# A selective-scan image block on one core: the first softplus, product and scan chained tile by tile

**Profiler page.** How to read it: one execution, slowest core, us unless ns; L and a number is a source line. 1 busy time by engine, 2 the same in 40 slices (tenths; PEclk the granted TensorE clock), 3 DMA queues, 4 the chain that set the end, 5 groups by cost and what they waited for, 6 DMA issues and landing times.

```text
span 28303.8 us, 379548 instructions
## 1 busy us (share of the span) xinstructions
PE 24389.1 (86%) x77112; PEld 11777.3 (42%) x77112; DVE 23150.0 (82%) x20304; ACT 19980.7 (71%) x34928; POOL 19280.5 (68%) x9940
## 2 busy tenths in 40 slices
PE   8888888888888888888888888888888888888888
PEld 4444444444444444444444444444444444444444
DVE  8888888888888888888888888888888888888888
ACT  7777676766777666666777776767767777666766
POOL 7666666666766666666776666666667666666666
PEclk9999999999999999999999999999999999999999
DMA  2222222222222222222222222222222222222222
GB/s 81 69 69 69 69 70 69 70 69 66 81 71 69 69 69 69 69 70 69 66 81 70 69 69 69 70 69 70 69 65 82 70 69 70 69 69 70 69 69 65
DMA packets 1021206, 1983.30 MB, mean 70 GB/s; under 512 B 114832, under 2 KB 114960, under 8 KB 1014032
## 3 DMA queue, kind: packets, MB, share of 16 engines
q1 hardware_dynamic: 1019408, 1962.36, 22.9%
HBM read 1939.88 MB, written 22.02 MB: 69 GB/s over the span
## 4 chain that ended last, share of the span: by engine, by line
PE 28%; DVE 22%; issue 22%; POOL 13%; ACT 11%; DVEq 1%; POOLq 1%; ACTq 0%; DMA 0%; SPq 0%
PE ps L389 13%; DVE hb L863 11%; POOL hb L1044 10%; PE ps L305 8%; DVE hb L843 5%; DVE y L808 4%; PE ps L382 3%; ACT scaled L634 3%; POOL work L1010 2%; ACT a_side L663 2%; ACT y L612 2%; ACT ps L663 1%; PE ps L295 1%; PE ps L337 1%; PE ps L289 1%
## 5 line engine op out<-in xcount | busy, mean ns | idle before, releaser
L1044 POOL TENSOR_TENSOR hb<-hb,crep 128x1536 f32<-128x1536 f32 x4608 | 15892.4, 3454 | 1677.0 <-DVE hb L863 1474.3
L389 PE MATMUL ps<-hb,cst 128*128 128x512 f32 x27648 | 13749.6, 636 | 1869.8 <-POOL hb L1044 1408.9
L389 PEld LDWEIGHTS ps<-hb,cst 128*128 128x128 f32 x27648 | 5166.2, 200 | 7453.0 <-issue 5453.2
L663 ACT ACTIVATE ps<-work,a_neg 128x512 f32<-128x512 f32 x6912 | 4726.5, 684 | 3389.1 <-DVE hb L863 3325.8
L634 ACT ACTIVATE scaled<-xnr,bt 128x384 f32<-128x384 f32 x9216 | 5474.8, 606 | 0.0
L1040 POOL COPY carry<-hb 128x3 f32 x2304 | 437.6, 190 | 6938.3 <-DVE hb L863 6933.2
L663 ACT ACTIVATE a_side<-work,a_neg 128x512 f32<-128x512 f32 x6912 | 4848.9, 714 | 0.0
L863 DVE TENSOR_TENSOR_SCAN hb<-a_side,carry,ps 128x512 f32<-128x512 f32 x3456 | 4214.0, 1261 | 682.7 <-PE ps L382 675.4
L382 PE MATMUL ps<-cst,scaled 128*128 128x128 f32 x27648 | 4038.5, 283 | 784.9 <-DVE hb L863 698.7
L863 DVE TENSOR_TENSOR_SCAN hb<-a_side,ps 128x512 f32<-128x512 f32 x3456 | 4013.0, 1203 | 822.7 <-PE ps L382 785.2
L382 PEld LDWEIGHTS ps<-cst,scaled 128*128 128x128 f32 x27648 | 3225.7, 144 | 2753.6 <-issue 1246.2
(11 more groups left out here) (118 smaller groups left out, 18169.0 us busy)
## 6 DMA issues: line engine op xcount, KB each, us to landing
crep<-rows_bc SPq DMA_DIRECT2D x4608, 256.0 KB, 3.2
brep<-rows_bc SPq DMA_DIRECT2D x2304, 256.0 KB, 3.3
wout<-w_out SPq DMA_DIRECT2D x36, 1641.0 KB, 7.1
wscan<-w_scan SPq DMA_DIRECT2D x36, 870.0 KB, 4.5
win<-w_in SPq DMA_DIRECT2D x36, 785.0 KB, 4.9
rows_bc<-xd SPq DMA_DIRECT2D x144, 128.0 KB, 2.0
x<-x_in SPq DMA_DIRECT2D x4, 768.0 KB, 5.7
out<-x SPq DMA_DIRECT2D x4, 768.0 KB, 4.4
```

The lines of the kernel that those rows point to most:

```text
L389: mm = pe.matmul(ps[:, Y0 + d, :], ident, hb[:, m, d, :], start=start, stop=stop)
L663: nc.scalar.activation(to, delta(kh)[:, s % DT, :], ACT.Exp, scale=a_neg[:, bass.ds(k * N * DT + i * STEPS + s, 1)]).then_inc(exp_done, 1)
L1044: pool.tensor_tensor(hb[:, nn, :, :], hb[:, nn, :, :], spread_c(crep, nn), ALU.mult)\
```

**Old kernel.**

| What | Value |
|---|---|
| Measured median | 28,227.9 us |
| Profiled execution: time / span | 28,305.69 / 28,303.8 us |
| Mean granted TensorE clock | 0.933 of full speed |
| TensorE / VectorE / ScalarE / GpSimd busy | 86% / 82% / 71% / 68% |
| L1044 GpSimd product with C | 3454 ns each |
| L863 VectorE scan | 1202 to 1263 ns each |
| L843 VectorE product with B, three tiles at once | 1736 ns each |
| L663 / L634 ScalarE exponential / scaling | 684 to 714 / 606 ns each |
| Last `xc` written (pass at 767 us of the trace) | 839.09 to 840.24 us |
| First exponential of the scan in that pass | 864.71 us |
| Four activations of the first unit (L582 to L591) in it | 857.29 to 859.47 us |

**Reference program.**

```python
def vss_block(x, p):                              # DI = 384, N = 16, R = 12, K = 4
    xn = layer_norm(x, n1g, n1b)
    xv, z = split(xn @ in_w, 2); z = silu(z)
    xc = silu(depthwise_conv3x3(xv) + conv_b)     # (b, DI, L)
    xs = stack([rows, columns, rows reversed, columns reversed])
    x_dbl = einsum('bkdl,kcd->bkcl', xs, xproj_w)
    dts, Bs, Cs = split(x_dbl)                    # R, N, N rows
    delta = softplus(einsum('bkrl,kdr->bkdl', dts, dt_w) + dt_b)
    A = -exp(A_logs)
    # step: h = exp(delta*A)*h + (delta*u)*B ;  y = sum_n h*C
    ys = ssm_scan(xs, delta, A, Bs, Cs) + Ds * xs
    y = sum of the four directions
    x = x + (layer_norm(y) * z) @ out_w
    return x + mlp(layer_norm(x))
```

**Change tried.** ScalarE's z activations and TensorE's z projections are interleaved with the three `xc` tiles. TensorE runs the dt matmuls ahead of the last group of the `xc` projection; VectorE instead of ScalarE keeps the column rows and the transposed B copies. The row-walking directions are stored and loaded as soon as their rows are there, the column-walking ones later. In the first body of the first stage VectorE does, for each tile, the softplus steps, its own product with B and the scan before the next tile; ScalarE's third softplus tile, its copies of the transposed delta*u (alternating with their scalings) and the first unit's four activations move into the body, behind its exponentials. VectorE's first body is written out ahead of the loop.

```diff
@@ sync
-                    for k in range(K):
-                        sp.wait_ge(rows_ready, it * (KP * NH) + (k % KP + 1) * NH)
-                        sp.dma_start(rows_bc[k], x_rows(k, B_ROW, 2 * N)).then_inc(bc_stored, 16)
-                    sp.wait_ge(bc_stored, 16 * (it + 1) * K)
...
+                    store_rows(0)
+                    rows_stored(0)
+                    load_rows(0, 0)
+                    store_rows(1)
+                    rows_stored(1)
@@ tensor
+                    for m in range(DT):
+                        project_in(m)
...
                     for t in range(DT):
+                        project_in(DT + t)
                         pe.wait_ge(xc_ready, ONE + it * DT + t + 1)
                         for q in range(KP):
                             for j in range(NH):
...
+                                if t < DT - 1 or q == 0 or j == 0:
+                                    project_x(t, q, j)
...
                     for d in range(DT):
                         pe.matmul(ps[:, V[d], :], dt_columns(0, d), x_rows(0, DTS, R + 1)[:, 0:HALF],
                                   start=True, stop=True).then_inc(v_ready, 1)
-                    pe.wait_ge(rows_ready, (it + 1) * (KP * NH))
+                    pe.wait_ge(rows_ready, (it + 1) * NH)
+                    project_x(DT - 1, 1, NH - 1)
...
+                    turn_b(0)
+                    pe.wait_ge(cols_ready, (it + 1) * NH)
+                    pe.wait_ge(bt_ready, KP * it + 1)
                     unit(1, 0)
...
+                    turn_b(1)
@@ scalar
+                    keep_rows(0)
+                    keep_rows(1)
+                    first_steps(0)
+                    first_steps(1)
...
-                    for step in unit_steps(0, it * US)[:4]:
-                        step()
...
+                            if start and s < DT:
+                                if s == 1:
+                                    first_steps(2)
+                                act.wait_ge(v_delta, it * DT + s + 1)
...
-                            if s < 3:
+                            if start and s == 2:
+                                for c in range(TC):
+                                    keep_turn(Y0 + c % DT, 0, c, it * BODIES_L + c)
+                                    scale_turned(kh, i, gb, 0, c)
+                            elif start and s == 3:
+                                for step in unit_steps(0, gu)[:4]:
+                                    step()
+                            elif s < 3 and not start:
                                 for c in ((0, 1), (2,), (3,))[s]:
                                     scale_turned(kh, i, gb, 0, c)
...
-                    for c in range(TC):
-                        keep_turn((Y0, Y0 + 1, Y0 + 2, V[1])[c], 0, c, it * BODIES_L + c)
@@ vector
+                    for j in range(NH):
+                        dve.wait_ge(xd_summed, it * (KP * NH) + NH + j + 1)
+                        dve.tensor_scalar(xd[:, 1, j * HALF:(j + 1) * HALF], ps[:, XD[NH + j], :], one_row, None, ALU.add)\
+                            .then_inc(cols_ready, 1)
...
+                            def first_times_b(d):
+                                dve.wait_ge(b_ready, PLAIN + gb * PLAIN + 1)
+                                dve.wait_ge(acc_done, gb * BODY + 1)
+                                dve.wait_ge(v_du, it * DT + d + 1)
+                                i = dve.tensor_tensor(hb[:, 0, d, :], du(0)[:, d, :], ps[:, BB, :], ALU.mult)
...
                             for nn in range(BODY):
-                                scan(nn, 0)
-                                scan(nn, 1)
-                                if nn + 1 in PLAINS:
-                                    times_b(nn + 1)
-                                scan(nn, 2)
+                                for d in range(DT):
+                                    if start and nn == 0:
+                                        first_delta(d)
+                                        first_times_b(d)
+                                    if d == DT - 1 and nn + 1 in PLAINS:
+                                        times_b(nn + 1)
+                                    scan(nn, d)
+                                    if start and nn == 0 and d < KP:
+                                        keep_b(d)
+                                    if start and nn == 1 and d == 0:
+                                        positive_and_log()
```

More of the change, by code:

```diff
@@ L134, in build_program @@
         VAR = [2, 7]
+        XD = [0, 1, 2, 7]
         def delta(kh):
@@ L200, in build_program @@
         v_step, v_sum, v_delta, v_du = sem("v_step"), sem("v_sum"), sem("v_delta"), sem("v_du")
-        rows_ready = sem("rows_ready")
-        b_ready, bc_stored = sem("b_ready"), sem("bc_stored")
+        rows_ready, cols_ready = sem("rows_ready"), sem("cols_ready")
+        b_ready = sem("b_ready")
+        bc_stored = [sem(f"bc_stored{q}") for q in range(KP)]
         b_copied = [sem(f"b_copied{q}") for q in range(PLAIN)]
@@ L206, in build_program @@
         scaled_ready, b_turned = sem("scaled_ready"), sem("b_turned")
+        first_mult = sem("first_mult")
         exp_done, mult_done, scan_done, hc_done, acc_done = sem("exp_done"), sem("mult_done"), sem("scan_done"), sem("hc_done"), sem("acc_done")
@@ L244, in _, with store_rows @@
                     sp.dma_start(wout[:, :], w_out[bass.ds(l, 1)].rearrange("l p w -> (l p) w")).then_inc(wout_loaded, 16)
-                    for k in range(K):
-                        sp.wait_ge(rows_ready, it * (KP * NH) + (k % KP + 1) * NH)
+                    def store_rows(q):
+                        sp.wait_ge((rows_ready, cols_ready)[q], (it + 1) * NH)
                         sp.sem_inc(space_seen, 1)
-                        sp.dma_start(rows_bc[k], x_rows(k, B_ROW, 2 * N)).then_inc(bc_stored, 16)
@@ L250, in _ @@
-                    sp.wait_ge(bc_stored, 16 * (it + 1) * K)
-                    sp.sem_inc(space_seen, 1)
-                    for kh in range(KH):
[L253 to L269, removed]
+                        for k in (q, q + KP):
+                            sp.dma_start(rows_bc[k], x_rows(k, B_ROW, 2 * N)).then_inc(bc_stored[q], 16)
@@ new lines, in rows_stored, with load_rows, row @@
+                    def rows_stored(q):
+                        sp.wait_ge(bc_stored[q], 16 * (it + 1) * KP)
+                        sp.sem_inc(space_seen, 1)
+                    def load_rows(kh, i):
+                        k, j = stage(kh)[:2]
+                        gb = it * BODIES_L + kh * BODIES + i
+                        def row(n):
+                            return rows_bc[k, bass.ds(n, 1), j * HALF:(j + 1) * HALF].to_broadcast([128, HALF])
+                        for m in range(BODY):
+                            if m in PLAINS:
+                                p = PLAINS.index(m)
+                                sp.wait_ge(b_ready, gb * PLAIN + p + 1)
+                                sp.sem_inc(space_seen, 1)
+                                sp.dma_start(brep[:, p, :], row(i * BODY + m)).then_inc(b_copied[p], 16)
+                            sp.wait_ge(hc_done, gb * BODY + m + 1)
+                            sp.sem_inc(space_seen, 1)
+                            sp.dma_start(crep[:, m, :], row(N + i * BODY + m)).then_inc(c_copied[m], 16)
@@ L271, in _ @@
+                    store_rows(0)
[3 more added lines that the diff above has]
+                    rows_stored(1)
+                    for kh in range(KH):
+                        with sp.Fori(1 if kh == 0 else 0, BODIES) as i:
+                            load_rows(kh, i)
                 sp.wait_ge(y_evac, ONE + (b + 1) * (depth * KH * DT))
@@ L320, in _, with project_in, project_x @@
                     g = 0
-                    for m in range(2 * DT):
+                    def project_in(m):
                         for j in range(NH):
                             pe.wait_ge(ln_out, 2 * e + j + 1)
-                            q = g - RING
+                            q = m * NH + j - RING
                             free = (xv_ready, it * IN_G // 2 + q + 1) if q < IN_G // 2 else (z_ready, it * IN_G // 2 + q - IN_G // 2 + 1)
-                            project(g, 128, lambda t: in_w[0:CP, t, m * 128:(m + 1) * 128],
+                            project(m * NH + j, 128, lambda t: in_w[0:CP, t, m * 128:(m + 1) * 128],
                                     lambda t: xn[0:CP, t, j * HALF:(j + 1) * HALF], CT, free if q >= 0 else None)
-                            g += 1
+                    def project_x(t, q, j):
+                        mm = pe.matmul(ps[:, XD[q * NH + j], :], xproj[:, q, t, :], walk(xc[:, t, :], q == 1, j),
+                                       start=t == 0, stop=t == DT - 1)
+                        if t == DT - 1:
+                            mm.then_inc(xd_summed, 1)
+                    for m in range(DT):
+                        project_in(m)
```

(100 more changed lines are left out.)

**Effect.** Change in run time: +0.27%.

The changed kernel takes 28,300.2 us against 28,226.7 us, medians of eleven runs each: a ratio of 1.0027 (95% interval 1.0018 to 1.0036), 73.5 us slower, or 2.0 us in each of 36 passes.

A forecast was written before the change was run, and what follows sets the result against it. The bound was a loop that GpSimd nearly fills, entered when the second state's third scan ends. That came 1.3 to 3.4 us later per pass; 36 x 2.3 us is 83 us, so 28,310 us, range 28,170 to 28,385.

The forecast's parts named there:

- The first scan comes earlier, and that doesn't count: Head of each pass: first scan near 854.6 instead of 865.5 us; what counts is when the second state's third scan ends.
- The way named as the strongest to the other side: GpSimd's first product, 3.3 us sooner, carries through the loop: 28,110 us; chance of a faster kernel 0.16.
- The third tile's delta*u comes late: Ahead of the transposes: third tile's product ready near 864.2 us, where the transposes began at 861.12 us before.
- ScalarE's alternating copies and scalings, then the unit activations, delay the second state's scans: Behind the transposes: alternation takes some 5 us, to 870.4; four unit activations (2.2 us) delay the next exponential to 874.5.
- 1.3 us per pass at the high clock, 3.4 us at the low, the middle of 2.3 us taken: Loss where the second state's scans end, by TensorE's clock; 36 x 2.3 us is 83 us; chance of slower 0.59.
- the clock at one gap: TensorE's clock after the gap: low gives 3.4 us per pass; kept high by the shorter gap, 1.3 us.

**Why the prediction was right.**

The forecast was 28,310 us, 0.3% slower, and 28,300.2 us was measured. Main cause: VectorE does product, scan and copy of one 128-channel tile before it begins the softplus of the next, which holds up the third tile's delta*u, and with it the transposes and all scans of the second state. The first scan starts 11.7 us sooner, but the second state's first scan no sooner than before, and unit work between that state's scans makes its last one 1.5 us later. GpSimd's second product, behind which GpSimd is busy for 88% of the scan, waits for them and starts after 37.3 us instead of 35.8 us. It was shown by undoing the order alone, with small filler matmuls holding TensorE's clock up behind the scan: the changed kernel took 28,104 us, with the softplus of all tiles first it took 27,916 us, the kernel before 27,997 us. So without the chaining the change gains 81 us, and the chaining costs 188 us. Times within a pass are counted from the start of the last `xc`, as means of 35 passes.

- *The first scan comes earlier, and that doesn't count.* Right. It starts after 14.3 us instead of 26.0 us, and GpSimd's first product after 26.3 instead of 30.2 us; the kernel is still 73.5 us slower. The way named as the strongest to the other side, that the earlier first product carries through the loop (28,110 us), did not happen: GpSimd waits 2.70 us for the second state's scans, against 0.97 us before.
- *The third tile's delta*u comes late.* Right. Reckoned at the low clock, the transposes were forecast about 3 us later than before. With the projection ahead of them at the high clock they start 2.2 us later (23.8 instead of 21.6 us); with the z projections put back ahead, which brought the low clock back, 3.9 us later (25.5 us). With the softplus of all tiles first they start after 19.5 us.
- *ScalarE's alternating copies and scalings, then the unit activations, delay the second state's scans.* Right for the unit activations, not for the alternation. Alternating made good what the transposes lost: from the transposes to the second state's first scan it is 6.8 us instead of 8.9 us, and this scan starts after 30.6 us, where it started after 30.5 us. (The forecast's own times, at the low clock, have 7.4 us there and the scan 1.6 us later than before; with the low clock brought back it came 1.8 us later.) The loss against the kernel before appears behind that scan, at the four unit activations and VectorE's unit sum: moving these forward, with nothing else changed, brought the second product from 37.3 back to 35.9 us, and the kernel to 0.9978 of the kernel before beside it (28,238.8 us). So the loss at the second product needs both, the chaining and the unit work behind it; undoing either takes it away.
- *1.3 us per pass at the high clock, 3.4 us at the low, the middle of 2.3 us taken.* Both bounds nearly came out. The high clock held in all 35 passes that were read: the first three groups of the last projection took 3.70 us in each, and the second product came 1.53 us later than before. With the z projections put back ahead the three groups took 5.47 us, and it came 3.24 us later. So the middle did not occur: 36 x 1.53 = 55 us, and that the forecast of 83 us came so near to 73.5 us is in part luck, by the next two points.
- *What the sum left out.* First, z activations now stand ahead of the last `xc` on ScalarE and delay it by 0.7 us per pass, 25 us. Second, the second body lasts longer: from second product to second product 19.5 us against 18.3 us, because six sums of TensorE ran at the low clock in most passes. The timeline of TensorE in the changed kernel, in one pass and in the next:

```profile
876.51 4.54 PE L424 MATMUL ps<-hb,cst 128*128 128x512 f32 x6 [1.90 <-POOL hb L1113]
```

```profile
1652.66 2.84 PE L424 MATMUL ps<-hb,cst 128*128 128x512 f32 x6 [1.89 <-POOL hb L1113]
```

  The same six matmuls behind the same gap take 4.54 us in 26 of the 35 passes, and the body lasts 20.0 us in each of these; in the nine others they take 2.84 us and it lasts 18.3 us, as in the kernel before (18.3 to 18.6 us in all 35). In the first of the two passes VectorE then waits for the turned-back products that TensorE makes behind these sums:

```profile
881.52 2.33 DVE L920 TENSOR_TENSOR_SCAN hb<-a_side,ps 128x512 f32<-128x512 f32 x2 [2.60 <-PE ps L417]
```

  This is no part of the chaining: with the z projections put back ahead and the chaining kept, no pass has it, and with the softplus of all tiles first 29 passes have it. A part of all this is given back later in the scan: from the last `xc` to the last store of y a pass is 1.65 us longer than before, so the scan and the late `xc` make (1.65 + 0.70) x 36 = 85 us in the two traces; 73.5 us were measured, with the clock behind the scan in between. With fillers the same two terms are 2.54 and 1.17 us, 133 us; the two profiled spans differ by 121 us, the medians by 107 us.
- *What held the range.* The forecast named the clock at one gap as its uncertainty. The larger one lay elsewhere: with the softplus of all tiles first but without fillers, the kernel came to 1.0019 of the kernel before beside it and not to the 0.997 expected, because the stretch behind the scan, which that edit doesn't touch, went from 135.7 to 140.2 us per pass, at a granted clock of 0.892 of full speed instead of 0.953. Why the clock falls more often at the same gap in one kernel than in another stays open. Of the other parts of the change, the column rows and B copies on VectorE and the earlier stores of the rows were not tested by themselves.

**What to carry to other kernels.**

A chain to the first result of a loop is not the chain to the loop: find the instruction from which the bound engine runs without gaps, and count when that one starts. Finishing one tile completely before the next brings the first result sooner and the last input later, and whoever needs all tiles pays. Where TensorE works in bursts with gaps, read an edit by stretches, and hold the clock up with filler matmuls in all variants before comparing them; otherwise a gain can vanish in a part that was not edited: doing all softplus first was worth 188 us with fillers, and without them the ratios to the kernel before (1.0019 and, chained, 1.0027) could not be told apart.

**What the runs showed of the hardware.**

TensorE's granted clock has two levels here, 2.4 and 1.2 GHz, and falls or stays behind the same gap: twelve matmuls took 5.4 us in 22 passes of the changed kernel and 7.1 us in the 13 others, behind the same 2.83 us without work, and six took 2.84 or 4.54 us behind the same 1.9 us. It differs between executions too: in a second profiled execution of the changed kernel the twelve were long in 10 passes, and with the softplus of all tiles first the kernel ran from 28,239.5 us (mean granted clock 0.937) to 28,379.2 us (0.934). The Trainium skill (page "TensorE: Matmul & The Clock Gate", section "What's actually happening") says that the moment of the change differs from run to run of the same kernel; these runs agree.

In the 55 us behind the scan, 20, 24 and 14 small matmul instructions in three gaps, 1.7 to 2.8 us of them in each, came with a clock of 1.000 in every pass, and with those in the first norm they made the kernel before 0.75% faster (27,997.0 us, interval 0.62% to 0.89%). The Trainium skill (the same page, section "Why this matters for your kernels") advises against idle gaps between bursts of matmuls to avoid drops in the middle of a kernel; the fillers agree.
